# A seven-layer graph network on one core: 24 gather buffers instead of 12, a new order of the gathered chunks, earlier rows of the last strip, and a decoder tail in its own buffers

### What is the reference?

```python
def _L0_gnn_ref(x, edge_index, ...):                 # gated graph network, 5 steps
    src, dst = (edge_index[0], edge_index[1])
    h = jnp.maximum(x @ enc_w1.T + enc_b1, 0.0) @ enc_w2.T + enc_b2
    def step(h, w):
        m = h @ w
        agg = jax.ops.segment_sum(m[src], dst, num_segments=n_nodes)
        gi = agg @ gru_wih.T + gru_bih
        gh = h @ gru_whh.T + gru_bhh
        ...
        r = jax.nn.sigmoid(ir + hr)
        z = jax.nn.sigmoid(iz + hz)
        n = jnp.tanh(i_n + r * h_n)
        return ((1.0 - z) * n + z * h, None)
    h, _ = jax.lax.scan(step, h, conv_w)
    h = jnp.maximum(h, 0.0)
    out = jnp.maximum(h @ dec_w1.T + dec_b1, 0.0) @ dec_w2.T + dec_b2
    return jax.nn.sigmoid(out)

def _L1_gnn_ref(x, W1, b1, W2, b2, edge_src, edge_dst):   # two mean-aggregating layers
    ...
    def layer(h, W, b):
        s = jax.ops.segment_sum(h[edge_src], edge_dst, num_segments=n)
        neigh_mean = s / denom
        return jax.nn.relu((h + neigh_mean) @ W + b)
    h = layer(x, W1, b1)
    z = layer(h, W2, b2)
    return z

x = _layernorm(x + _L0_gnn_ref(...), axis=-1)        # x (6250, 128), 100000 edges
x = _layernorm(x + _L1_gnn_ref(...), axis=-1)
return x
```

### What does the change do?

The number of gather buffers `SLOTS` goes from 12 to 24, with one semaphore for two buffers, and waits and frees in pairs. The fixed rule `due(n, c)` is replaced by `gather_plan(layer)`: it steps through the program of a layer with constants for the time of each stage, of a dense tile and of a gather, and places a pair of gathered chunks behind the first dense chunk by whose end it would have landed (10 us after its issue by these constants); what is left at the last dense chunk of the layer is put there. In `PLANS` the rows of strip 6 stand ahead of the third chunk (2) of the next layer's first unit instead of the fifth (4), with its second gates at chunk 1; in the decoder the stages of strips 4, 5 and 6 are put in another order. The decoder's tail writes the second product, the sigmoid and the normalised result to `x1_s`, and adds into `x_s`, where it used `o_s` and `t_g`, which belong to the gates; the load of the next `x_s` moves behind the store of the rows. TensorE's waits of gates and decoder stages count what has in fact run before them.

```diff
--- before.py
+++ after.py
@@ -45,11 +45,10 @@
 TURN = (0, 1, 2, 3, 5, 4, 6)
 GTILES = tuple(range(5 * TPS, 6 * TPS)) + tuple(range(6 * TPS + SIDE // P, TILES))
 GT, NCH = len(GTILES), 18
-SLOTS = 12
+SLOTS = 24
 EDGE_PAD = NCH * P + P
 SCRATCH = 23904
-FIRST_GATHER, GATHER, TILE_TIME, UNIT_TIME = 45.0, 1.3, 1.0, 49.0
-POOL_DMA = ("span_in", "near2_in", "near_in0", "near_in1", "near_in2", *(f"edge_in{i}" for i in range(SLOTS)))
+POOL_DMA = ("span_in", "near2_in", "near_in0", "near_in1", "near_in2", *(f"edge_in{i}" for i in range(SLOTS // 2)))
 
 CH = TPS * W
 REG = STRIPS * P * TILES * W
@@ -76,14 +75,14 @@
     "mean1": {n: at(n - 1, sums=0, hid=1, y=3) for n in range(1, 4)},
     "mean2": {n: at(n - 1, sums=0, mean=2) for n in range(1, 4)},
 }
-PLANS["gru"].update({4: at(3, sums=0, gates0=0, gates1=1, rows=3) + at(5, sums=3, gates0=3, gates1=4, rows=6),
-                     5: at(4, sums=0, gates0=0, gates1=1, rows=5), 0: at(6, sums=0, gates0=0, gates1=0, rows=4)})
-PLANS["decode"].update({4: at(3, sums=0, gates0=0, gates1=1, dec1=2, dec2=3, x1T=4) + at(5, sums=4, gates0=4, gates1=5, dec1=6, dec2=6),
-                        5: at(5, x1T=0) + at(4, sums=0, gates0=1, gates1=2, dec1=4, dec2=5, x1T=6),
-                        0: at(6, sums=0, gates0=0, gates1=0, dec1=2, dec2=3, x1T=5)})
+PLANS["gru"].update({4: at(3, sums=0, gates0=0, gates1=1, rows=3) + at(5, sums=2, gates0=3, gates1=4, rows=6),
+                     5: at(4, sums=0, gates0=0, gates1=1, rows=4), 0: at(6, sums=0, gates0=0, gates1=1, rows=2)})
+PLANS["decode"].update({4: at(3, sums=0, gates0=0, gates1=1, dec1=2, dec2=2, x1T=4) + at(5, sums=4, gates0=5, gates1=6),
+                        5: at(4, sums=0) + at(5, dec1=0, dec2=1) + at(4, gates0=2, gates1=3) + at(5, x1T=4) + at(4, dec1=5, dec2=6),
+                        0: at(6, sums=0) + at(4, x1T=1) + at(6, gates0=1, gates1=2, dec1=3, dec2=4, x1T=6)})
 PLANS["mean1"].update({4: at(3, sums=0, hid=1, y=2) + at(5, sums=3, hid=4, y=5),
-                       5: at(4, sums=0, hid=1, y=4), 0: at(6, sums=0, hid=1, y=4)})
-PLANS["mean2"].update({4: at(3, sums=0, mean=1) + at(5, sums=3, mean=4), 5: at(4, sums=0, mean=2), 0: at(6, sums=0, mean=2)})
+                       5: at(4, sums=0, hid=1, y=3), 0: at(6, sums=0, hid=1, y=2)})
+PLANS["mean2"].update({4: at(3, sums=0, mean=1) + at(5, sums=3, mean=4), 5: at(4, sums=0, mean=2), 0: at(6, sums=0, mean=1)})
 KINDS = ("gru",) * 4 + ("decode", "mean1", "mean2")
 
 
@@ -94,22 +93,42 @@
     return [(stage, of, strip) for when, stage, strip in PLANS[KINDS[of]][n] if when == c]
 
 
-def due(n, c):
-    def until(n, c):
-        if (n, c) == (UNITS - 1, STRIPS - 1):
-            return GT * NCH
-        tiles = min(2 * CUTS[c + 1], TILES) * (DENSE[n][1] / W)
-        when = n * UNIT_TIME + tiles * TILE_TIME
-        return max(0, min(GT * NCH, int((when - FIRST_GATHER) / GATHER)))
-
-    low = 0 if (n, c) == (0, 0) else until(n - (c == 0), (c - 1) % STRIPS)
-    chunks = list(range(low, until(n, c)))
-    cut = next((k for k, i in enumerate(chunks) if i % NCH == 0), len(chunks) if low % NCH else 0)
-    return chunks[:cut], chunks[cut:]
-
-
-def tile_ends(n, c):
-    before, after = due(n, c)
+def gather_plan(layer):
+    rows_at, delay = {"gru": ("rows", 8.0), "decode": ("dec2", 20.0), "mean1": ("y", 10.0)}.get(KINDS[layer - 1] if layer else "", ("", 0.0))
+    clock, begun, issued, used, plan = 0.0, 8.0 if layer == 0 else None, [], [], {}
+    for n in range(UNITS):
+        for c in range(STRIPS):
+            for stage, _, _ in stages(layer, n, c):
+                clock += STAGE_US.get(stage, 0.0)
+                if n == 0 and stage == rows_at:
+                    begun = clock + delay
+            clock += DENSE_US * (min(2 * CUTS[c + 1], TILES) - 2 * CUTS[c]) * DENSE[n][1] / W
+            chunks = []
+            while begun is not None and len(used) < GT * NCH:
+                i = len(used)
+                when = max(begun, issued[-1] + GATHER_US if issued else 0.0, used[i + 1 - SLOTS] if i >= SLOTS else 0.0) + GATHER_US
+                if when + LANDING_US > clock and (n, c) != (UNITS - 1, STRIPS - 1):
+                    break
+                issued += [when - GATHER_US, when]
+                chunks += [i, i + 1]
+                clock = max(clock, when + LANDING_US) + 2 * EDGE_US
+                used += [clock, clock]
+            cut = next((k for k, i in enumerate(chunks) if i % NCH == 0), len(chunks))
+            plan[n, c] = chunks[:cut], chunks[cut:]
+    return plan
+
+
+STAGE_US = {"gates0": 3.7, "gates1": 3.7, "rows": 1.8, "dec1": 1.6, "dec2": 1.8, "x1T": 1.8, "hid": 3.2, "y": 3.6, "mean": 1.8}
+DENSE_US, GATHER_US, LANDING_US, EDGE_US = 0.765, 1.31, 10.0, 0.115
+GATHERS = [gather_plan(layer) for layer in range(7)]
+
+
+def due(layer, n, c):
+    return GATHERS[layer][n, c]
+
+
+def tile_ends(layer, n, c):
+    before, after = due(layer, n, c)
     return [i // NCH for i in before + after if i % NCH == NCH - 1]
 
 
@@ -219,7 +238,7 @@
         sure, sure_a = sb("sure", [P, 6]), sb("sure_a", [P, 6])
 
         aggS, r_g, z_g, t_g, n_g, h_new = (work[:, i, :] for i in range(6))
-        d1, o_s, x_s, x1_s = (work[:, i, :] for i in (0, 4, 6, 7))
+        d1, x_s, x1_s = (work[:, i, :] for i in (0, 6, 7))
         agg_hi, agg_lo, h_hi, h_lo = (gate_in[:, i, :] for i in range(4))
         rdeg_s, u_s, h1a, h1b, y_s = (work[:, i, :] for i in (1, 2, 3, 4, 5))
         o_w = h1a
@@ -271,7 +290,7 @@
             norm_set max_set max_all scales_set m0_ps m0_hi m0_lo sums0 sums half_a half_b rows_out edge_set
             edge_used agg_set a_free rows_clear
             h_hi_set h_lo_set parts_hi parts_lo gates rz n_in n_set h_set h_kept rows_m hi_set lo_set dec1_ps
-            d1_set dec2_ps o_set sig_set x_rows v_set var_set dev_set x1_set x1_kept x1T_ps_set x1T_set rdeg_in
+            d1_set dec2_ps o_set sig_set x_rows var_set dev_set x1_set x1_kept x1T_ps_set x1T_set rdeg_in
             u_set hid1_ps h1_set y_ps y_set y_kept last_in mean_set mean_ps out_set stored
             steps_dve steps_act tail_set deg_set deg_out sure_set sure_all""".split()
         s = {n: sem(n) for n in names}
@@ -372,7 +391,7 @@
                             else:
                                 sp.wait_ge(s["sums0"], (layer + 1) * UNITS)
                             load(layer + (n + 1) // UNITS, (n + 1) % UNITS, c)
-                        for j in tile_ends(n, c):
+                        for j in (tile_ends(layer, n, c) if layer < 7 else ()):
                             if layer == 0 and j + 1 < GT:
                                 hot_keep(j + 1)
                             to, tile = divmod(layer * GT + j + 2, GT)
@@ -415,11 +434,11 @@
                 pool.wait_ge(s["rows_out"], 32 * STRIPS * (layer + 1))
                 for i in range(GT * NCH):
                     n = layer * GT * NCH + i
-                    if n >= SLOTS:
-                        pool.wait_ge(s["edge_used"], n - SLOTS + 1)
+                    if n >= SLOTS and n % 2 == 0:
+                        pool.wait_ge(s["edge_used"], n - SLOTS + 2)
                     pool.indirect_dma_start(edge_rows[:, n % SLOTS, :], None, rows_d[layer % 2],
                                             bass.IndirectOffsetOnAxis(ap=idxT[:, i:i + 1], axis=0),
-                                            bounds_check=NPAD - 1, oob_is_err=False).then_inc(edge_in[n % SLOTS], 16)
+                                            bounds_check=NPAD - 1, oob_is_err=False).then_inc(edge_in[n % SLOTS // 2], 16)
 
             gathers(0)
             pool.wait_ge(s["sure_set"], 1)
@@ -513,7 +532,7 @@
                 return ACT.Copy if layer == 5 else ACT.Identity
 
             def tiles_out(layer, n, c):
-                for j in tile_ends(n, c):
+                for j in tile_ends(layer, n, c):
                     act.wait_ge(s["edge_used"], (layer * GT + j + 1) * NCH)
                     if 0 < layer < 6:
                         act.wait_ge(s["half_b"], q_of(layer - 1, 5 if j < TPS else 6) + 1)
@@ -600,14 +619,14 @@
                     act.activation(d1.rearrange("p (a b) -> p a b", a=2), psG[:, 0:2, 0:H], ACT.Relu, bias=c_dec1[:, :]).then_inc(s["d1_set"], 1)
                 if stage == "dec2":
                     act.wait_ge(s["o_set"], i + 1)
-                    act.activation(t_g, o_s, ACT.Sigmoid).then_inc(s["sig_set"], 1)
+                    act.activation(x1_s, x1_s, ACT.Sigmoid).then_inc(s["sig_set"], 1)
                     deviation(i)
-                    if i < STRIPS - 1:
-                        x_load(TURN[i + 1])
                 if stage == "x1T":
                     high(q, layer, strip, s["x1_set"], i + 1, x1_s, X1_SCALE)
                     act.dma_start(x1_d[strip, :, :], x1_s).then_inc(s["x1_kept"], 16)
                     rows_store(q + 1, strip, layer + 1)
+                    if i < STRIPS - 1:
+                        x_load(TURN[i + 1])
```

(37 more changed lines are left out.)

### Where does the old version spend its time?

How to read it: one execution, slowest core, us unless ns; L and a number is a source line. 1 busy time by engine, 2 the same in 40 slices (tenths; PEclk the granted TensorE clock), 3 DMA queues, 4 the chain that set the end, 5 groups by cost and what they waited for, 6 DMA issues and landing times.

```text
span 2508.0 us, 33054 instructions
## 1 busy us (share of the span) xinstructions
PE 2216.9 (88%) x13508; PEld 1374.6 (55%) x13508; DVE 830.6 (33%) x1532; ACT 494.1 (20%) x611; POOL 1312.9 (52%) x1285
## 2 busy tenths in 40 slices
PE   5566899999999999999999999999989999898995
PEld 2455555565565655556556565566654555455452
DVE  5999822242122321223222232233452001102122
ACT  3677311121111211112111121121231000100000
POOL 2000276651677617766167761766533767437773
PEclk8567899999999999999999999999999999999997
DMA  3246455545555455544555445565354555655663
GB/s 116 94 172 205 179 180 153 157 121 169 160 187 158 131 163 168 183 151 121 166 171 188 156 134 161 170 201 180 111 177 137 191 187 179 197 178 194 231 199 79
DMA packets 225645, 410.90 MB, mean 164 GB/s; under 512 B 118911, under 2 KB 159229, under 8 KB 224718
## 3 DMA queue, kind: packets, MB, share of 16 engines
q1 hardware_dynamic: 76294, 276.35, 32.2%
q0 software_dynamic: 41040, 84.20, 12.1%
q10 hardware_dynamic: 108152, 48.16, 7.2%
HBM read 341.15 MB, written 67.44 MB: 163 GB/s over the span
## 4 chain that ended last, share of the span: by engine, by line
PE 67%; DMA 10%; DVE 10%; issue 7%; POOL 5%; ACT 1%; POOLq 0%; ACTq 0%; DVEq 0%
PE banks L1252 45%; DMA scratch<-m_rows,idxT 9%; POOL scratch L420 5%; PE banks L1332 4%; PE banks L1333 3%; PE banks L1334 3%; PE banks L1325 2%; DVE scratch L784 2%; DVE scratch L787 2%; PE banks L1326 2%; PE banks L1358 1%; PE banks L1401 1%; PE banks L1408 1%; DVE scratch L782 1%; PE banks L1244 1%
## 5 line engine op out<-in xcount | busy, mean ns | idle before, releaser
L420 POOL DMA_INDIRECT scratch<-m_rows,idxT x1260 | 1295.4, 1028 | 1061.2 <-issue 329.2
L1252 PE MATMUL banks<-ring,parts 128*128 128x448 fp8e3 (+1 forms) x4312 | 869.4, 361 | 4.3 <-ACT ring L471 1.7
L1252 PE MATMUL banks<-ring,arena 128*128 128x448 fp8e3 (+1 forms) x3234 | 646.6, 359 | 0.0
L1252 PEld LDWEIGHTS banks<-ring,parts 128*128 128x128 f16 x4312 | 421.2, 99 | 407.4 <-issue 40.1
L1252 PEld LDWEIGHTS banks<-ring,arena 128*128 128x128 f16 x3234 | 314.2, 99 | 298.5 <-issue 20.9
L1325 PE MATMUL banks<-scratch 128*128 128x128 fp8e3 x1260 | 182.3, 222 | 120.7 <-DMA scratch<-m_rows,idxT 118.6
L1325 PEld LDWEIGHTS banks<-scratch 128*128 128x128 f16 x1260 | 123.0, 98 | 165.5 <-DMA scratch<-m_rows,idxT 137.3
L1219 PE MATMUL banks<-scratch 128*128 128x125 f16 x1010 | 111.4, 286 | 86.2 <-DVE scratch L787 75.4
L1326 PE MATMUL banks<-scratch 128*128 128x128 fp8e3 x1260 | 182.0, 222 | 0.0
L526 ACT ACTIVATE arena<-banks,c_gate 128x448 f32<-128x448 f32 x70 | 44.3, 633 | 635.2 <-PE banks L1334 635.2
L1012 DVE SCALAR_TENSOR_TENSOR arena<-banks,c_hh,arena 128x448 f32<-128x448 f32 x70 | 47.9, 684 | 346.8 <-ACT arena L526 346.8
(11 more groups left out here) (220 smaller groups left out, 1825.8 us busy)
## 6 DMA issues: line engine op xcount, KB each, us to landing
ring<-pair_counts SPq DMA_DIRECT2D x136, 896.0 KB, 4.6
ring<-pair_counts SPq DMA_DIRECT2D x102, 672.0 KB, 4.5
scratch<-m_rows,idxT POOLq DMA_INDIRECT x1260
scratch<-edge_hot SPq DMA_DIRECT2D x60, 288.0 KB
pair_counts<-ring SPq DMA_DIRECT2D x3, 5600.0 KB, 16.7
ring<-pair_counts SPq DMA_DIRECT2D x28, 512.0 KB, 4.1
m_rows<-parts ACTq DMA_DIRECT2D x56, 224.0 KB
pair_counts<-arena SPq DMA_DIRECT2D x2, 5600.0 KB, 16.8
```

Source lines behind the costliest of these rows:

```text
L420: pool.indirect_dma_start(edge_rows[:, n % SLOTS, :], None, rows_d[layer % 2], bass.IndirectOffsetOnAxis(ap=idxT[:, i:i + 1], axis=0), bou ...
L1252: return pe.matmul(psA[:, b, 0:width], m_rows[layer % 2][:, part, t * P:(t + 1) * P], pair[:, b * H:b * H + width, r], start=t == part == ...
```

### How long did it take before?

| | |
|---|---|
| time, median of 3 runs (lowest, highest) | 2514.84 us (2514.18, 2519.05) |
| the profiled execution: its own time, its span | 2509.22 us, 2508.0 us |
| busy: TensorE, VectorE, ScalarE, GpSimd | 88%, 33%, 20%, 52% |

### What was predicted before the run?

The kernel was taken as bound by TensorE, where the change acts by its in-order stream; 55 + 15 + 20 + 6 + 15 - 16 = 95 us, from 2514.8 to 2420 us, range 2385 to 2462.

### Did it help?

The kernel now needs 5.1% less time.

The changed kernel takes 2391.60 us (median of 4 runs, 2386.63 to 2395.56) against 2516.95 us before: 0.9494 of it, 95% interval 0.9461 to 0.9527. That is 125 us faster, where 95 us were forecast; the time lies inside the forecast range.

The account below looks back on a forecast made before the run.

Parts of the forecast that it names:

- The main cause: Gathers are late because let go late: GpSimd stands 260.3 us until TensorE has used an older chunk, with only 12 buffers.
- the earlier rows of the last strip: Layers fed by GRU steps and the one behind: gathers start about 10 us sooner, strip 6's rows moving ahead two chunks.
- the order laid out by the gathers' own pace: With 24 buffers, layers fed by GRU steps and the one behind them lose nearly all their stalls on gathers: 55 us.
- The clock: At 0.93 to 0.99 in the stretches concerned, the clock gives back about 15 us.
- The last layer: Bounded by GpSimd's gather issue; two chunks sooner gives 9.5 us and fewer blocks some 6 more: 15 us.
- The layer behind the decoder: Bounded by GpSimd; first gather about 5 us later, last landed at 2165 where the layer ended near 2192: 20 us.
- The decoder's own waits: In the decoder, the waits of 9.2 us for the normalised rows mostly go: 6 us.
- New waits: Loss of 16 us: above all TensorE waiting for the new state at the rows' matmuls, and lumps of gathers.
- The lumps of gathers: Gathers lumped at the end of a layer, counted within the 16 us set against the gains.

### Why was the prediction right, and where its steps missed?

The forecast was 2420 us, 95 us faster, with a range of 2385 to 2462 us. It came to 2391.6 us, 125 us faster. The direction and the main mechanism were right; several terms were mis-sized and one reason was wrong. That the total came within 30 us is in part luck: the terms missed by more than that, in both directions.

**The main cause: 24 gather buffers.** The forecast said that gathers landed late because GpSimd was not allowed to issue them, with 12 buffers, until TensorE had used an old chunk. That was shown both ways. With only the buffers raised to 24 the kernel took 2421.4 us against 2521.4 us beside it, a ratio of 0.9616; with everything changed except the buffers it took 2517.4 us, a ratio of 0.9997. With only the buffers, GpSimd's waits for TensorE fell from 260.3 to 55.8 us and TensorE's stalls on gathers from 118.6 to 55.7 us. The buffers alone are 97 of the 125 us.

**The second part: the earlier rows of the last strip.** The forecast counted about 10 us sooner for the gathers. Behind a GRU step they came 13 us sooner (27.4 instead of 40.4 us after the last dense matmul of the layer ahead), behind the first mean 11 us (25.7 instead of 36.3). On top of the 24 buffers alone, with nothing else changed, the early rows took the ratio to the kernel before from 0.9616 to 0.9415, about 51 us, as the two traces show too (50.8 us): 28.4 us fewer stalls on gathers, 14.8 us less busy time of TensorE, and 9.0 us that the forecast left out. With the second gates of strip 6 one dense chunk later, TensorE waits less for VectorE at the gates: of the 18.5 us (11.3 and 7.2) in the profile before, 9.5 us (2.3 and 7.2) were left in that kernel. The other 7.2 us went only in the kernels that carry the rest of the change as well.

**The reason that was wrong: the order laid out by the gathers' own pace.** The forecast took 55 us for layers 0 to 4 and named both the buffers and the laid-out order. The order, with the rest of the change, costs instead: 24 buffers and early rows alone took 2366.8 us (0.9415), the whole change 2393.2 us (0.9511) on the same chip. 25.9 us of the difference of 27.2 us between their traces lie in layers 0 to 3, where no decoder stage runs. There TensorE stalls on gathers for 23.6 us with the whole change and not once without the new order, and is busy 5.7 us longer; against that, 4.1 us of waits at the rows' matmuls stand where 7.2 us at the gates stood. So the placing of the chunks is where the time goes, not the decoder. What it does there can be read by matching the 180 gathers of a layer with their first matmuls. In layers 1 to 3 the fixed order of before, with 24 buffers and early rows, used a chunk 17.0 to 17.1 us (median) after its issue had ended and never sooner than 7.9 us: no stall on a gather. The laid-out order used it after 9.5 to 9.8 us, at the least after 1.9 us: two stalls a layer, at chunks 52 and 138, of 1.3 to 3.4 us. In layer 0 the medians are 23.4 and 11.2 us, and two stalls of 4.5 and 4.1 us stand at chunks 62 and 140. So the plan that was to leave gathers more time left them less. The moves of strips 4 and 5 in the same plans were not timed by themselves. In the last layer the new order gives 6 us: it puts the last 14 dense matmuls ahead of the last gathered chunk, and the kernel ends 25.8 instead of 31.6 us after that chunk.

In layers 0 to 4 together the stalls on gathers fell from 67.7 to 26.2 us in the changed kernel, 41 us where the forecast expected 55.

**The clock was sized at a third.** The forecast gave 15 us to the clock that comes back once the stalls are gone. The same 13508 matmuls kept TensorE busy for 2216.9 us before and 2170.2 us after: 46.7 us less. The price of one long stall was in the profile before: after a stall of 3.65 us the granted clock was 0.69 over 9 us, and 32 dense matmuls took 8.97 us instead of 6.22, so 2.75 us. In the changed kernel, 4.00 us of idleness were followed by 2.8 us at a granted clock of 0.51. The step that failed was to price it from the mean clock of the stretches instead of from what stands behind each stall. The mean hides it: in the last layer it was 0.93 before and after, and the same matmuls still took 249.7 us instead of 262.5; 16.5 of its 17.8 us of stalls now stand at its very end, with few matmuls behind them. That all of the 46.7 us is the clock is inferred, not shown; the mean granted clock of the whole span rose from 0.933 to 0.942. The Trainium skill, TensorE: Matmul & The Clock Gate (Part 1: The HAM clock gate), says that the clock follows how busy the array has been and has two levels, 1.2 and 2.4 GHz. The trace agrees: the clock was down behind 4.00 us of idleness, at 0.51, and back at 1.00 after 2.8 us of work.

**The last layer: 15 us forecast, 19.3 us measured** from its first dense matmul to the end of TensorE's last matmul (294.1 to 274.8 us). The reason was right: it is bounded by GpSimd, whose 180 gathers take 240 us in the changed kernel at 1.30 us each with a few longer ones, so an earlier start comes back in full. With 24 buffers and the old order, early rows let the layer's first gather come 10.6 us sooner (25.7 instead of 36.3 us), and the layer was 11.1 us shorter (311.8 to 300.7 us). Most of the rest is the 6 us of the new order. The stalls that remain are lumped at its end, seven of 2.0 to 3.1 us. The Trainium skill, DMA: Bandwidth & Descriptors (SWDGE vs HWDGE vs iDMA), says that for DMAs issued from GpSimd a processor of GpSimd computes the descriptors. No run here shows that work itself; the trace agrees that the pace is GpSimd's own: 1.00 us busy and 0.30 us between two gathers, however free the buffers are.

**The layer behind the decoder: 20 us forecast, 8.1 us measured** (310.8 to 302.7 us). That comparison is unfair to the forecast, because the new decoder plan puts both gates of strip 6 and one transposition, some 9 us of TensorE, behind the layer's first dense matmul, where they stood ahead of it. With only the buffers raised the layer took 284.6 us, 26.2 us less, so the reason given, that it is bounded by the gathers, held: there it used its last chunk 243 us after its first gather, where the forecast counted 241. Layers 4 and 5 together went from 653.1 to 626.7 us. What failed is the start: the forecast let the first gather come 5 us later; it came 16 us later (63.1 instead of 46.9 us), because gates, second product and rows of the last strip all moved back in the new decoder plan, and the layer's first dense product waited 8.9 us for VectorE to write the rows of the strip updated before. The stalls on gathers there still fell from 23.6 to 9.4 us.

**The decoder's own waits: 6 us forecast, about nothing in waits.** The waits of 9.2 us for the normalised rows went, and the 8.9 us just named came. With the old decoder plan put back in the changed kernel the ratio was 0.9503 against 0.9494 with the new: no difference that the runs can show. In the traces layers 4 and 5 took 632.2 us with the old plan and 626.7 us with the new, so a few us may be left of the 6.

**New waits: 16 us forecast, and 16 us net came, but not where they were looked for.** The forecast feared TensorE waiting for the new state ahead of the rows' matmuls. That wait didn't appear; those matmuls wait 4.1 us in all, for ScalarE's eviction of the gathered sums. The others are the 8.9 us at the first dense product of layer 5, 2.8 us in the first mean, and 3.3 us more than before in the last layer, at evictions and in the tail. The lumps of gathers that the forecast also feared did come, at the end of the last layer; they are counted above with the stalls on gathers.

Together, from the two profiles: 65.2 us of stalls on gathers, 46.7 us of busy time, 18.5 us of waits at the gates and 9.2 us of decoder waits are gone, 139.6 us. The spans differ by 123.3 us, so 16.3 us of other waits came net; the new ones named here are 19.1 us, and small waits elsewhere are about 3 us shorter. Beside the forecast, the stalls on gathers were sized too large (90 us for all layers, 65.2 measured), the clock too small by 32 us, and the gates' 18.5 us were left out.

### What carries over to other kernels?

When a slow producer is let go only by a consumer that works in program order, look first at how long the producer is held, and add buffers before any order is refined: here that was 97 us of 125. Whether it is held at all says little by itself: in the fastest kernel GpSimd still waits 75.7 us for TensorE, 66.5 us of it in layers where TensorE never stalls on a gather. Leave an in-order consumer more slack than the mean landing needs, since a plan laid out with constants aims at the moment of landing and a deviation becomes a stall that the clock can charge again. (A laid-out plan with more slack was not run here; the looser order that did better is the old fixed one.) When a change has several parts, time them apart: two parts of this one give 148 us, and the rest takes 26 us back.

### What did the runs show that had not been expected?

- The price of a stall in clock. 65 us fewer stalls on gathers came with 47 us less busy time for the same matmuls. It is no fixed rate: with everything but the buffers there were 139.6 us of stalls, 21 us more than before, and a busy time of 2212.6 us, 4 us less; 24 buffers and early rows alone had half the stalls of the whole change (27.3 against 53.4 us) and 5.6 us more busy time. What stands behind a stall counts.
- How far landings spread. A chunk whose landing ended a stall of over 0.8 us was used, in all but one case of these traces, 1.5 to 8.0 us after the end of its issue (where chunks are waited for in pairs this counts from the first of the two, and the second is issued 1.3 us later). A slack of 7.9 us at the least was enough for none to stall in layers 1 to 3.
- The early rows were worth about 51 us under one order of the chunks and 8 us under another (there without those behind the mean, which are 11 of the 51). What goes there with early rows is 9.1 us of waits at the gates; the 13 us by which the gathers start sooner bring nothing that the traces show, as the stalls were 54.2 us with late rows and 57.3 us with early ones.
